# Causal-mask marks carried in 48 and 64 rows in place of 43 and 45, in an attention and mixture-of-experts block

**Profiler page.** The page is one execution under the profiler, slowest core; times in us unless marked ns, Lnnn a source line. Parts: engine busy times, 40 slices in busy tenths (PEclk is TensorE's granted clock), DMA queues, the critical chain, the costliest instruction groups (busy, mean ns, idle before and its releaser), DMA issues.

```text
span 538.8 us, 5857 instructions
## 1 busy us (share of the span) xinstructions
PE 381.3 (71%) x2065; PEld 179.2 (33%) x2065; DVE 271.1 (50%) x624; ACT 222.9 (41%) x413; POOL 97.0 (18%) x128
## 2 busy tenths in 40 slices
PE   7200891000008989999879999998979999884996
PEld 6100550000003343454334354333335344321732
DVE  4200892000003699959668647847863785501343
ACT  2100141000005656687434567536756755583500
POOL 7300006000002403101924015000040440001100
PEclk9655666555556999999969999999998999998799
DMA  4035000000041400015004420000003300000000
GB/s 128 24 57 84 10 22 25 24 24 24 24 119 29 56 7 2 1 40 121 2 10 50 107 53 20 2 1 21 2 0 80 80 2 0 21 0 1 0 1 19
DMA packets 21165, 17.43 MB, mean 32 GB/s; under 512 B 6290, under 2 KB 17890, under 8 KB 21138
## 3 DMA queue, kind: packets, MB, share of 16 engines
q1 hardware_dynamic: 20722, 16.69, 14.5%
q10 hardware_dynamic: 416, 0.39, 0.2%
HBM read 9.65 MB, written 1.15 MB: 20 GB/s over the span
## 4 chain that ended last, share of the span: by engine, by line
PE 50%; SPq 24%; DVE 11%; ACT 4%; POOL 4%; issue 3%; DMA 3%; POOLq 0%; ACTq 0%; DVEq 0%
PE bank L850 46%; SPq L376 10%; DVE mn L768 7%; SPq L416 7%; SPq L395 5%; DMA qa<-qp 2%; ACT pr L628 2%; POOL xn L503 2%; SPq L409 1%; PE bank L997 1%; POOL rstd L494 1%; PE bank L883 1%; ACT L628 1%; POOL sl L572 1%; ACT fT L663 0%
## 5 line engine op out<-in xcount | busy, mean ns | idle before, releaser
L768 DVE TENSOR_REDUCE mn<-bank 128x1 f32<-128x512 f32 (+3 forms) x304 | 186.6, 656 | 175.4 <-PE bank L850 174.8
L628 ACT ACTIVATE pr<-bank 128x512 f32<-128x512 f32 x288 | 159.7, 600 | 176.2 <-PE bank L850 175.0
L850 PE MATMUL bank<-qa,ka 93*128 93x512 bf16 x288 | 110.6, 395 | 82.3 <-DMA qa<-shiftT 80.3
L850 PE MATMUL bank<-ka,qa 91*128 91x128 bf16 (+3 forms) x576 | 113.7, 291 | 44.1 <-DMA qa<-qp 32.3
L850 PEld LDWEIGHTS bank<-qa,ka 93*128 93x128 bf16 x288 | 28.3, 101 | 165.7 <-DMA qa<-shiftT 80.5
L850 PEld LDWEIGHTS bank<-ka,qa 91*128 91x128 bf16 x576 | 51.4, 104 | 93.2 <-issue 45.7
L850 PE MATMUL bank<-pr,va 128*32 128x512 f32 x576 | 79.0, 621 | 0.7 <-ACT pr L628 0.7
L850 PE MATMUL bank<-hT_parts,up_parts 128*128 128x512 f32 x216 | 65.6, 436 | 1.2 <-DVE sl L840 1.1
L850 PEld LDWEIGHTS bank<-hT_parts,up_parts 128*128 128x128 f32 x216 | 40.7, 199 | 18.7 <-issue 6.3
L572 POOL TENSOR_TENSOR sl<-sl,comb_wide 128x512 f32<-128x512 f32 x24 | 29.9, 1278 | 52.2 <-ACT sl L632 27.4
L850 PE MATMUL bank<-sl,w_out 128*128 128x512 f32 x72 | 37.3, 599 | 0.0
(11 more groups left out here) (128 smaller groups left out, 267.2 us busy)
## 6 DMA issues: line engine op xcount, KB each, us to landing
comb_wide<-comb_rows SPq DMA_DIRECT2D x6, 1024.0 KB, 9.8
qa<-qp SPq DMA_DIRECT2D x24, 128.0 KB
qa<-q_marks SPq DMA_DIRECT2D x4, 688.0 KB
xs<-in_L_attn_x SPq DMA_DIRECT2D x4, 256.0 KB, 5.7
out_x<-xs SPq DMA_DIRECT2D x4, 256.0 KB, 3.2
sl<-in_L_ffn_e_win SPq DMA_DIRECT2D x1, 512.0 KB, 37.0
sl<-in_L_ffn_e_vin SPq DMA_DIRECT2D x1, 512.0 KB, 9.7
w_out<-in_L_ffn_e_wout SPq DMA_DIRECT2D x1, 512.0 KB, 5.2
```

The lines of the kernel that those rows point to most:

```text
L628: act.activation(pr[:, n % NPB, g, :], s_bank[in_s[x] % NS][:, :], ACT.Exp, scale=SCALE).then_inc(s_read, 1)
L768: v.tensor_reduce(mn[:, place[u] % 2, part, h:h + n], m_bank[k % NM][:, 0:n * w].rearrange("p (n w) -> p n w", w=w), AX.X, ALU.max, negate ...
L850: return pe.matmul(out, lhsT, rhs, start=start, stop=stop, skip_group_check=True)
```

**Timings so far.**

- Time, median of 3 runs: 540.81 us (540.5 to 543.04)
- The profiled execution, time: 540.85 us
- The profiled execution, span of the trace: 538.8 us
- PE busy: 381.3 us (71%)
- DVE busy: 271.1 us (50%)
- ACT busy: 222.9 us (41%)
- POOL busy: 97.0 us (18%)
- Transfers of marks of queries (qa<-q_marks): 4, of 688.0 KB each
- Transfers of marks of keys (ka<-k_marks): 2, of 90.0 KB each

**Computes.**

```python
mod = (silu(c) @ wmod).reshape(2, 6, 1, 128)            # sa, ca, ga, sb, cb, gb
h = layernorm(x) * (1 + ca) + sa
qkv = h @ w_attn                                         # q: 128 wide; k and v: 8 wide each
att = einsum('bhqd,bkd->bhqk', q, k) / sqrt(8)
att = where(causal, att, -inf);  att = softmax(att)
y = einsum('bhqk,bkd->bhqd', att, v)
x = x + ga * (y @ w_proj)
h = layernorm(x) * (1 + cb) + sb
g = sigmoid(h @ gate_w.T);  topv, topi = top_k(g, 4)     # 16 experts, 64 wide
x = x + gb * (shared_expert(h) + sum over experts of weight * expert(h))
```

**Patch.**

`MROWS` becomes `QROWS` + 48 = 96, so each transfer of query marks covers 48 rows (48 to 95) in place of 43. The five added rows hold zeros in `q_marks`. The two rows of the maximum move to 96 and 97, and `SROWS` becomes 98. The transfers of key marks cover 64 rows (48 to 111) in place of 45, of which the multiplications read those up to 97. Everything that is written with `MROWS` or `SROWS` follows: the depth of the score and maximum multiplications (96 and 98 rows), the copies to `ka` on line 754, and the two rows that each shift is sent to.

```diff
@@ -37,7 +37,7 @@
     QROWS = len(PRODUCTS) * HD
     MG = 3
-    MROWS = QROWS + (P + MG - 1) // MG
+    MROWS = QROWS + 48
     SROWS = MROWS + 2
@@ -392,8 +392,8 @@
             for b in range(B):
-                sp.dma_start(ka[QROWS:SROWS, 1, b, :].rearrange("p (t k) -> p t k", k=P),
-                             k_marks[QROWS:SROWS, :].unsqueeze(1).broadcast_to([SROWS - QROWS, TB, P])
+                sp.dma_start(ka[QROWS:QROWS + 64, 1, b, :].rearrange("p (t k) -> p t k", k=P),
+                             k_marks[QROWS:QROWS + 64, :].unsqueeze(1).broadcast_to([64, TB, P])
                              ).then_inc(k_marks_in, 16)
```

**After the run.** New time over old: 0.815, so faster.

The changed kernel takes 441.54 us (median of 4 runs, 439.45 to 443.8); the kernel before, run beside it, 541.92 us (4 runs, 540.5 to 543.54). The ratio is 0.815, 95% interval 0.809 to 0.820: faster by 18.5%. The forecast was 436.7 us in 429 to 455. The profiled execution took 439.45 us, 101.4 us less than the profiled execution before; its span is 436.9 us, 101.9 us less. Ratios leave out slow executions, those over 1.5% above the fastest of the same kernel, of which there were two (439.33 and 440.89 us, both of the last kernel under "Statistics and normalisation early", the first of them the traced one).

The account below looks back on a forecast made before the run. SP's queue, 24% of the chain, was taken as held by mark transfers on one DMA engine, leaving two PE holes. 540.85 - 26.6 (start) + 1.0 (first shift) - 77.5 (long hole) - 1.0 (clock) = 436.7 us, range 429 to 455.

Parts of the forecast that it names:

- between the holes: From PE's start to the second hole: a new wait of 1.0 us (0 to 3) for the first shift.
- The mechanism: Mark transfers of 43 rows use one DMA engine and hold SP, making PE holes of 32.26 and 80.33 us.
- Duration of a transfer of marks: One 48-row query-mark transfer (786 KB): 3.7 us at the expert spread's rate, bounds 2.0 and 12.8 us.
- Start: PE's wait for the first chunk's q: start at 26.2 instead of 52.79, 26.6 us saved (21.4 to 27).
- The first shift: Its transfer queues behind the second chunk's q: a new PE wait of 1.0 us (0 to 3).
- The long hole: PE's 80.3 us wait for the third unit's shift: 2.8 us left, 77.5 saved; bounds nothing or 15 left.
- Rival 1: Marks spread but run at q's rate, about 61 GB/s: 473.9 us; chance 0.10 with the stretch between.
- Rival 3: Nothing left of either hole's tail, marks at 2.0 us, clock kept: 431 us; within the forecast's 0.86.
- Rival 2: Marks do not spread, one engine carries 48 rows at 32.6 us a transfer: 554.4 us, slower; chance 0.03.
- Cover that is gone: POOL's work finished during the long hole, normalised rows 2 us before PE's use: cost 0, up to 1 us.
- Clock: PE's granted clock after the long hole probably stays up instead of 0.50: 1.0 us saved (0 to 3).
- More rows in a multiplication: Five more rows in the multiplications cost nothing visible, at worst 0.6 us over 864 multiplications.

Follow-up runs that it names:

- Statistics and normalisation early: Changed kernel with third and fourth chunk statistics and third chunk normalisation moved early; its last kernel also issues weights behind the third unit's shift: 436.66 us, ratio 0.801.
- the two split kernels: Changed kernel with marks sent as 43 and 5 rows, for the first chunk only (464.69 us) or for the other three chunks only (520.1 us).
- the last experiment: Changed kernel with the second chunk's q transfers issued only when the first chunk's q has landed: 444.05 us, ratio 0.818.

**Why the prediction was right, and where its terms were off.**

The profiled execution came out 2.75 us above the forecast of 436.7, and the median, 441.54, 4.8 us above it. Against the profiled execution the terms differ by +1.7 (start), -1.1 (between the holes), -0.5 (long hole), +2.1 (clock) and +0.5 (the execution's time is 2.55 us over its span, 2.05 before), each rounded. That they cancel in part is luck. The rest of the 4.8 is that the forecast took the median as equal to the profiled execution, which held before; here the profiled one was the fastest of four.

*The mechanism* (one engine for 43 rows, SP held behind it, two additive holes) held: the divisor by 47 and 45 rows, the additivity by the two split kernels. The Trainium skill's rule in "DMA: Bandwidth & Descriptors" ("Why a DMA increments its semaphore by 16 and not by 1") gives 1, 1, 15 and 16 engines for 43, 47, 45 and 48 rows; the traces show shares of 0.07, 0.07, 0.90 and 0.97.

*Duration of a transfer of marks*: 3.7 us forecast, 3.4 measured (786 KB at 229 GB/s). The neighbouring row, the expert spread, was the right one to take. The lower bound of 2.0 us, which kept each engine's 24 GB/s, is not reached. Nor is the 2.4 us that the prediction estimated from the memory ports of the Trainium skill ("SBUF — State Buffer", "Door 1: The DMA port swizzle (why `[64,N]` ≈ `[32,N]`)").

*Start*: PE at 26.2 forecast, 27.93 measured, so 24.9 us saved and not 26.6. Of the terms that the change sets, this is the one that was mis-sized most. The first marks and the key marks were through at about 13.3, not 12.9, about when q's first bytes were to move (13.2). The rest is the step "its six transfers take 12.8 us: 26.0, and PE starts at 26.2": I read 12.8 us from the DMA share, which ends before the landing, and the last experiment shows over 1.6 us between the two.

*The first shift*: 1.0 us of new wait forecast, none measured. PE reached its first scores 12.62 us after its start (before: 12.63). The second chunk's q ended at about 38.7 as forecast (39), but PE came 1.7 us later than forecast and found the shift landed. The error of the start and this one cancel in part.

*The long hole*: 2.8 us left forecast, 2.28 measured; the shift landed by 60.3, forecast 60.2. Rival 1, marks at the rate of q, is out by the 229 GB/s. Rival 3 fails on the 2.28 us and on the start. Rival 2, one engine for all rows, is what 47 rows show: 553.4 us, where it gave 554.4 for 48.

*Cover that is gone*: POOL ended the normalised rows at 64.71 (61.57 + 3.14) and PE used them at 65.03. The margin was 0.3 us, not 2: the wait for the shift was 0.5 us shorter than forecast, and PE reached the transposes 4.70 us after it and not 5.9. It was used up as soon as the weights moved.

*Clock*: 1.0 us saved forecast. The stretch from the third unit's scores to the end took 375.45 us before (163.35 to 538.8) and takes 376.57 now, 1.1 us more, 2.1 us beside the forecast. The first part is as meant: from those scores to the transposes PE needs 4.70 us (60.33 to 65.03) instead of 5.90. The loss is elsewhere. The same stretch of work before and after:

```profile
395.00:407.00 12.00, 8.03 (x55) 4.00 (x56) 7.85 (x32) 4.82 (x10) 2.88 (x4) 0.94 0.00 0
```

```profile
290.20:302.20 12.00, 8.03 (x48) 3.93 (x52) 6.65 (x28) 4.64 (x9) 2.89 (x4) 0.79 0.00 0
```

PE's clock was 0.94 there before and 0.79 after, and VectorE had done 32 operations against 28: PE fell about 2.4 us behind. Both stretches start after the same 2 us of little work on PE. Such drops come and go from run to run. In the other trace of the changed kernel (437.48 us, where PE's first maximum started only at 29.15) everything from the third unit's scores on took 1.6 us less than before (373.86, from 61.94 to 435.8, against 375.45). So two executions of the same kernel bracket the 1.0 us that the forecast saved here. The four runs of the changed kernel have spans of 436.9 and 438.4 us at a mean clock of 0.93, and of 441.2 and 441.4 us at 0.923. A sum made against one execution can't be surer than that.

*More rows in a multiplication*: PE busy 381.3 and 381.4 us, nothing, as costed.

The terms as measured: 24.9 + 78.1 (80.33 - 2.28) + 0.1 between the two holes - 1.1 behind them = 101.9 (rounded), which is 538.8 - 436.9.

**What to carry to other kernels.**

When a queue stands still, look at what is moving, not at the instruction where it stands: a DMA share of 0.07, one engine of 16, ahead of it is the cause, and the number of partition rows decides it. Choose row counts with a divisor near 16 (45 or 48, not 43 or 47; 64 was some 4 us behind 48 here) and pad a prime count with rows that the arithmetic ignores. A stall this long covers the work of other engines, so after removing it read which of them ends just in time, because the last microseconds came back here only when that work moved too.

**What the runs showed of the hardware.**

- Sixteen engines moving marks together carry 229 GB/s, 14.3 each; fifteen carry about 212, 14.1 each; one alone carries 24. Spreading over 16 was worth a factor of 9.5 in rate here, not of 16, and one of 8.6 in the time of a transfer, which has five rows more.
- 64 rows kept that rate and then left half of the engines busy with marks for some 5 us more, at 97 GB/s; unexplained.
- A landing on chip was seen over 1.6 us after the DMA engines had gone quiet.
- In the first 14 us the matrix multiplications for q took 1.93 us in one execution (the last experiment) and 1.12 in the changed kernel's, at a granted clock that reads 1.00 in both. This shifted everything behind by up to 3 us and stays open. In two others (the key marks left as they were, and the changed kernel once more) they took 1.81 and 1.89, and there the clock reads 0.50 from 10 to 11 us.
